# A fused attention and feed-forward block in new instruction orders, with the copies of v moved to VectorE

## What was changed

All four engines get a new order of the same steps. The waits of two steps change with it: `scan` no longer names all its waits in one form of the loop, and `centre` gets one more wait. The copy of v moves from ScalarE to VectorE. On VectorE the maximum over the raw feed-forward weights (`max_w`) now comes before the first `norm_k`. The lists are cut here to their beginnings and one stretch each.

```diff
@@ TensorE @@
             k_proj(0, 0)
+            v_proj(0, 0)
             sum_squares(0, 0)
-            v_proj(0, 0)
             q_proj(0, 0)
             k_proj(1, 1)
+            scores(0, 0, 1)
             sum_squares(1, 1)
-            scores(0, 0, 1)
+            scores(0, 0, 0)
             q_proj(1, 1)
+            v_proj(1, 1)
...
             gate(2, 0)
             up(2, 0)
-            pe.wait_ge(S["x_copied"], 3)
-            keep_warm(2, 4)
...
@@ ScalarE @@
-            def copy_v(g, p):
-                after(act, "v_proj", g + 1)
-                after(act, "scored0", g - 1)
-                after(act, "scored1", g - 1)
-                nc.scalar.copy(cols(v_sb, p), ps_v).then_inc(S["v_copied"], 1)
...
             root_k(0, 0)
-            copy_v(0, 0)
+            copy_q(0, 0)
+            exp_lam(0, 0)
             exp_gam(0, 0)
-            exp_lam(0, 0)
-            copy_q(0, 0)
...
@@ VectorE @@
+            def copy_v(g, p):
+                after(dve, "v_proj", g + 1)
+                after(dve, "scored0", g - 1)
+                after(dve, "scored1", g - 1)
+                v.tensor_copy(cols(v_sb, p), ps_v).then_inc(S["v_copied"], 1)
...
             def scan(g, p):
                 if isinstance(g, int):
                     after(dve, "marked", g)
                     after(dve, "gapped", g)
                     after(dve, "centred", g)
                 else:
-                    after(dve, "centred", g)
+                    after(dve, "gapped", g)
...
             def centre(g, p):
+                after(dve, "grow_done", g)
                 after(dve, "fall_done", g)
...
+            max_w()
             norm_k(0, 0)
-            max_w()
-            pad_w()
+            copy_v(0, 0)
+            mask(0, 0, 1)
             scan(0, 0)
             tail(0, 0)
             norm_k(1, 1)
-            mask(0, 0, 1)
+            copy_v(1, 1)
             middle(0, 0)
+            gaps(0, 0)
+            centre(0, 0)
             mark(0, 0)
-            centre(0, 0)
+            write(0, 0)
+            pad_w()
             invert_w()
...
@@ GpSimd @@
             grow_u(1, 1)
-            root_var(0, 0)
             sum_logs(3, 1)
             grow_u(2, 0)
-            quantise_w()
+            root_var(0, 0)
             sum_logs(4, 0)
+            grow_u(3, 1)
             root_var(1, 1)
-            grow_u(3, 1)
...
```

More of the change, by code:

```diff
@@ L574, in _ @@
             o_proj(0, 0)
+            q_proj(3, 1)
+            v_proj(3, 1)
             k_proj(4, 0)
-            q_proj(3, 1)
+            turn_u(1, 1)
             scores(2, 0, 0)
-            turn_u(1, 1)
             sum_squares(4, 0)
-            v_proj(3, 1)
             y_sums(1, 1)
+            q_proj(4, 0)
+            k_proj(5, 1)
+            o_proj(1, 1)
             scores(3, 1, 1)
-            q_proj(4, 0)
-            o_proj(1, 1)
-            k_proj(5, 1)
             turn_u(2, 0)
+            sum_squares(5, 1)
             scores(3, 1, 0)
-            sum_squares(5, 1)
-            v_proj(4, 0)
             y_sums(2, 0)
             q_proj(5, 1)
+            k_proj(6, 0)
+            v_proj(4, 0)
+            o_proj(2, 0)
             scores(4, 0, 1)
-            o_proj(2, 0)
-            k_proj(6, 0)
+            turn_u(3, 1)
             scores(4, 0, 0)
-            turn_u(3, 1)
+            y_sums(3, 1)
+            sum_squares(6, 0)
             v_proj(5, 1)
-            sum_squares(6, 0)
-            y_sums(3, 1)
+            o_proj(3, 1)
             scores(5, 1, 1)
             q_proj(6, 0)
-            o_proj(3, 1)
             k_proj(7, 1)
@@ L684, in _ @@
             turn_x(10, 0)
+            turn_h1(7, 1)
+            turn_h0(7, 1)
             gate(10, 0)
-            turn_h0(7, 1)
-            turn_h1(7, 1)
             up(10, 0)
+            down(7, 1)
             turn_x(11, 1)
-            down(7, 1)
+            turn_h1(8, 0)
+            turn_h0(8, 0)
             gate(11, 1)
-            turn_h0(8, 0)
-            turn_h1(8, 0)
             up(11, 1)
@@ L985, in _ @@
             log_ss(1, 1)
+            cross(0, 0, 1)
             root_k(1, 1)
+            copy_q(1, 1)
+            exp_lam(1, 1)
+            exp_rho(0, 0)
             exp_gam(1, 1)
[L988 to L991, removed]
             square_k(2, 0)
+            exp_anchor(0, 0)
+            exp_grow(0, 0)
             log_decay(1, 1)
-            exp_anchor(0, 0)
-            copy_v(1, 1)
-            exp_grow(0, 0)
-            cross(0, 0, 0)
@@ L998, in _ @@
-            log_ss(2, 0)
-            exp_fall(0, 0)
-            root_k(2, 0)
-            square_w()
[L1002 to L1011, removed]
+            log_ss(2, 0)
+            cross(1, 1, 1)
+            root_k(2, 0)
+            exp_fall(0, 0)
+            copy_q(2, 0)
@@ L1012, in _ @@
+            cross(0, 0, 0)
+            exp_gam(2, 0)
+            exp_lam(2, 0)
+            exp_rho(1, 1)
+            copy_u(0, 0)
+            log_decay(2, 0)
+            square_k(3, 1)
+            square_w()
             exp_grow(1, 1)
             log_ss(3, 1)
+            exp_anchor(1, 1)
+            exp_fall(1, 1)
             root_k(3, 1)
-            exp_fall(1, 1)
             exp_rho(2, 0)
+            cross(1, 1, 0)
+            cross(2, 0, 1)
             exp_gam(3, 1)
-            cross(1, 1, 0)
@@ L1035, in _ @@
-            copy_q(4, 0)
-            cross(3, 1, 1)
[L1037 to L1044, removed]
+            exp_rho(3, 1)
+            exp_fall(2, 0)
+            copy_q(4, 0)
+            exp_lam(4, 0)
+            exp_gam(4, 0)
+            log_decay(4, 0)
+            square_k(5, 1)
+            cross(2, 0, 0)
+            copy_u(2, 0)
@@ L1045, in _ @@
+            exp_grow(3, 1)
+            exp_anchor(3, 1)
+            log_ss(5, 1)
+            root_k(5, 1)
+            exp_rho(4, 0)
+            exp_fall(3, 1)
+            cross(3, 1, 1)
             cross(3, 1, 0)
-            exp_grow(3, 1)
-            exp_rho(4, 0)
+            exp_lam(5, 1)
+            exp_gam(5, 1)
             copy_q(5, 1)
-            exp_gam(5, 1)
-            exp_lam(5, 1)
-            cross(4, 0, 1)
             log_decay(5, 1)
+            exp_anchor(4, 0)
             square_k(6, 0)
@@ L1054, in _ @@
             copy_u(3, 1)
-            exp_anchor(4, 0)
+            exp_grow(4, 0)
+            cross(4, 0, 1)
             exp_fall(4, 0)
-            copy_v(5, 1)
-            square_x(0, 0)
             log_ss(6, 0)
-            exp_grow(4, 0)
             root_k(6, 0)
-            cross(4, 0, 0)
             exp_rho(5, 1)
             exp_lam(6, 0)
+            cross(4, 0, 0)
             exp_gam(6, 0)
+            log_decay(6, 0)
+            cross(5, 1, 1)
+            exp_grow(5, 1)
+            copy_u(4, 0)
@@ L1082, in _ @@
             exp_lam(7, 1)
             exp_gam(7, 1)
+            log_decay(7, 1)
+            cross(6, 0, 0)
+            cross(6, 0, 1)
             copy_u(5, 1)
-            log_decay(7, 1)
-            copy_v(7, 1)
-            exp_anchor(6, 0)
             exp_grow(6, 0)
-            cross(6, 0, 0)
+            copy_q(7, 1)
+            exp_rho(7, 1)
+            copy_gate_up()
+            cross(7, 1, 0)
             exp_fall(6, 0)
-            cross(7, 1, 1)
-            cross(7, 1, 0)
-            copy_gate_up()
@@ L1094, in _ @@
[L1094 to L1098, removed]
+            square_x(1, 1)
+            copy_x(0, 0)
+            exp_anchor(7, 1)
+            copy_u(6, 0)
+            exp_grow(7, 1)
+            exp_fall(7, 1)
+            silu_gate(0, 0)
+            cross(7, 1, 1)
             copy_down_weight()
-            exp_anchor(7, 1)
-            silu_gate(0, 0)
             copy_x(1, 1)
+            copy_u(7, 1)
@@ L1200, in _ @@
             copy_x(12, 0)
+            square_res(8, 0)
+            square_x(13, 1)
+            copy_h1(9, 1)
+            silu_gate(12, 0)
+            copy_h0(9, 1)
             norm_out(7, 1, 3)
-            copy_h1(9, 1)
-            copy_h0(9, 1)
-            square_x(13, 1)
-            silu_gate(12, 0)
             square_h(11, 1)
-            square_res(8, 0)
             base_h(11, 1)
+            copy_res(9, 1)
             copy_x(13, 1)
-            copy_res(9, 1)
+            norm_out(8, 0, 4)
+            square_x(14, 0)
             square_res(9, 1)
-            square_x(14, 0)
-            norm_out(8, 0, 4)
+            copy_h1(10, 0)
+            copy_h0(10, 0)
             silu_gate(13, 1)
-            copy_h0(10, 0)
-            copy_h1(10, 0)
             square_h(12, 0)
-            norm_out(9, 1, 4)
             copy_x(14, 0)
@@ L1662, in _ @@
             norm_k(1, 1)
-            mask(0, 0, 1)
+            copy_v(1, 1)
             middle(0, 0)
+            gaps(0, 0)
+            centre(0, 0)
             mark(0, 0)
-            centre(0, 0)
+            write(0, 0)
+            pad_w()
             invert_w()
-            write(0, 0)
-            gaps(0, 0)
-            norm_w()
```

(208 more changed lines are left out.)

226 lines of the change are left out of this document (102 added, 124 removed).

## The computation

```python
q, k, v = heads(Wq), heads(Wk), heads(Wv)
k = k / maximum(norm(k), 1e-12)
gamma, lam = sigmoid(Wg * k + bg), sigmoid(Wl * k + bl)
rho = (1.0 - lam) * gamma
# for every token t:
S = rho_col * S + (1.0 - rho_col) * (v_t outer k_t)
y_t = einsum('bhv,bhvk->bhk', q_t, S)
x = layernorm(x + y @ Wo.T)
h = silu(fp4_linear(x, w_gate)) * fp4_linear(x, w_up)
x = layernorm(x + fp4_linear(h, w_down))
```

## Where the time went without the edit

| | before |
|---|---|
| median of three runs | 204.31 us |
| the profiled execution, own time | 204.91 us |
| its span | 203.0 us |
| granted TensorE clock, mean | 0.986 |
| TensorE busy | 172.9 us (85%) |
| VectorE busy | 174.5 us (86%) |
| ScalarE busy | 163.7 us (81%) |
| GpSimd busy | 111.2 us (55%) |

### One profiled run, no edit

How to read it: one execution, slowest core, us unless ns; L and a number is a source line. 1 busy time by engine, 2 the same in 40 slices (tenths; PEclk the granted TensorE clock), 3 DMA queues, 4 the chain that set the end, 5 groups by cost and what they waited for, 6 DMA issues and landing times.

```text
span 203.0 us, 3904 instructions
## 1 busy us (share of the span) xinstructions
PE 172.9 (85%) x1041; PEld 115.0 (57%) x1043; DVE 174.5 (86%) x467; ACT 163.7 (81%) x362; POOL 111.2 (55%) x148
## 2 busy tenths in 40 slices
PE   7868878978998999889888888997999799997750
PEld 2223545554755668666446565775777576676640
DVE  1069779999999999999999999998999989989830
ACT  2488999958996999683554989997989989899990
POOL 0002515590718083661177589887788978594360
PEclk9999999999999999999999999999999999999995
DMA  6996000000000000000000001000000100000112
GB/s 178 381 300 165 0 5 2 0 0 0 3 0 2 5 0 2 3 0 2 0 0 3 0 0 55 27 2 26 26 0 27 31 26 27 26 3 27 52 32 61
DMA packets 7356, 7.61 MB, mean 37 GB/s; under 512 B 608, under 2 KB 5920, under 8 KB 7200
## 3 DMA queue, kind: packets, MB, share of 16 engines
q1 hardware_dynamic: 6624, 6.46, 10.3%
q10 hardware_dynamic: 704, 0.84, 1.4%
HBM read 5.20 MB, written 2.10 MB: 36 GB/s over the span
## 4 chain that ended last, share of the span: by engine, by line
DVE 27%; PE 24%; issue 17%; ACT 16%; POOL 13%; DVEq 1%; POOLq 0%; ACTq 0%
POOL h_round L2093 4%; POOL b_q L2100 3%; PE ps L482 3%; DVE x L1475 3%; PE ps L365 3%; DVE ps L1534 3%; PE ps L470 2%; PE ps L513 2%; ACT k_rn L780 2%; POOL rstd L2108 2%; DVE ps L1553 2%; DVE h_sum L1559 2%; PE ps L348 2%; PE ps L358 2%; PE ps L422 2%
## 5 line engine op out<-in xcount | busy, mean ns | idle before, releaser
L2057 POOL TENSOR_TENSOR log_inv<-log_gates 128x512 f32<-128x512 f32 x8 | 10.2, 1275 | 38.8 <-DVE cum L1398 38.8
L513 PE MATMUL ps<-wdT,hqT 128*128 128x130 f32 x180 | 25.9, 279 | 3.5 <-ACT hqT L894 2.4
L513 PEld LDWEIGHTS ps<-wdT,hqT 128*128 128x128 f32 x180 | 22.6, 190 | 7.3 <-ACT hqT L894 4.7
L2093 POOL TENSOR_TENSOR h_round<-h_magic,h_sum 128x704 f32<-128x704 f32 x14 | 23.7, 1695 | 5.5 <-DVE h_sum L1559 5.5
L470 PE MATMUL ps<-wgT,xqT 128*128 128x352 f32 x64 | 22.3, 471 | 3.6 <-ACT xqT L873 3.6
L482 PE MATMUL ps<-wuT,xqT 128*128 128x352 f32 x64 | 22.0, 466 | 0.4 <-DVE h_sum L1559 0.4
L2100 POOL TENSOR_TENSOR b_q<-h_round,block_scale 128x704 f32<-128x704 f32 x14 | 19.4, 1386 | 0.5
L2087 POOL TENSOR_TENSOR b_q<-x_round,block_scale 128x256 f32<-128x256 f32 x16 | 10.0, 622 | 16.5 <-DVE x_round L1528 16.5
L2065 POOL TENSOR_TENSOR u_sb<-wr,grow 128x256 f32<-128x256 f32 x16 | 11.6, 742 | 9.3 <-ACT grow L818 8.6
L878 ACT ACTIVATE silu<-ps 128x704 f32<-128x704 f32 x16 | 12.1, 754 | 4.8 <-PE ps L470 4.8
L470 PEld LDWEIGHTS ps<-wgT,xqT 128*128 128x128 f32 x64 | 10.9, 190 | 8.7 <-ACT xqT L873 5.3
(11 more groups left out here) (167 smaller groups left out, 522.6 us busy)
## 6 DMA issues: line engine op xcount, KB each, us to landing
out<-y_out SPq DMA_DIRECT2D x15, 128.0 KB, 1.8
xT<-x_by_feature SPq DMA_DIRECT2D x1, 1536.0 KB, 8.4
xT<-x_by_feature ACTq DMA_DIRECT2D x2, 256.0 KB, 4.8
wqkv<-w_qkv SPq DMA_DIRECT2D x1, 192.0 KB, 3.6
consts<-const SPq DMA_DIRECT2D x1, 192.0 KB, 4.0
w_raw<-w_down ACTq DMA_DIRECT2D x1, 176.0 KB, 4.5
w_raw<-w_up ACTq DMA_DIRECT2D x1, 128.0 KB, 4.2
w_raw<-w_gate SPq DMA_DIRECT2D x1, 128.0 KB, 5.1
```

The source lines that it names most:

```text
L513: pe.matmul(ps_dn[:, t, :], hqT[0:rows, p, t, c, :], wdT[0:rows, c, :], start=(c == 0), stop=False, skip_group_check=True)
L2093: gp.tensor_tensor(h_round[:, :], h_magic[:, :, :].rearrange("p t f -> p (t f)"), h_sum[:, :, :].rearrange("p t f -> p (t f)"), ALU.subtra ...
```

## Measured

Change in run time: +0.62%.

The kernel after takes 205.98 us (median of ten runs, 205.15 to 208.09) against 204.68 us for the kernel before (ten runs beside it, 203.91 to 205.88). The ratio is 1.0062 with a 95% interval of 1.0032 to 1.0092: it is slower by 0.6%, 1.3 us, where 1.6 us less had been forecast.

What follows compares the result with a forecast made beforehand. VectorE was taken to bound the kernel where the change acts. With 3.4 us added and 3.5 and 1.5 us taken away, the forecast was 1.6 us less: 202.7 us, range 199.0 to 206.0 us.

Steps and rivals of the forecast that it cites:

- copies of v added in the stretch where VectorE is full: VectorE, about 30 to 120 us: eight copies add 5.4 us, the first two or three fall into waits, 3.4 us land.
- 3.5 us won back: VectorE beside GpSimd: a new order keeps colliding steps apart and recovers 3.5 us of 5.7 us lost.
- 1.5 us of idle time filled: Pools of idle time filled early were to give another 1.5 us.
- The feed-forward order after 120 us: Feed-forward block after 120 us: the new order changes little, counted as nothing.
- the 1.7 us of ScalarE time: Early stretch, ScalarE full from 20 to 40 us: it gets 1.7 us of its time back.
- The four normalisations that had lost 2.4 us to GpSimd: VectorE at 40.10 us: 3.48 us beside GpSimd's additions and products, against 1.11 us at 76.67 us; 2.4 us lost.
- three tiny steps with 3.3 us: VectorE's gap, middle and first padding: single instances took 1.1 to 1.2 us instead of 0.15 us, 3.3 us lost.
- The route named for the other side: Collisions stay or are traded; 3.4 us stay in saturated VectorE, 1.5 us partly recovered: about 206.5 us; slower had chance 0.32.
- The weight maximum ahead of the first k: VectorE's start: the 1.35 us weight maximum moves into the 4.23 us wait before the first normalised k.

Runs made afterwards that it cites:

- the first experiments: The first four follow-ups (copies alone moved, copies back on ScalarE, TensorE filler, last 50 us in old orders), timed in turn with the kernel before, which took 205.1 us.

## Review

### Why the prediction was wrong

The forecast was 1.6 us less: 3.4 us for copies of v added in the stretch where VectorE is full, 3.5 us won back because VectorE steps would no longer meet GpSimd steps that hold them up, 1.5 us of idle time filled, and nothing for the orders behind 120 us. The kernel became 1.3 us slower, ratio 1.0062.

**The step that failed: "The feed-forward order after 120 us changes little, and I count nothing for it."** The main cause of the slower time that a run shows is the new order of the last 50 us. With the new orders kept up to about 150 us and the old ones put back behind it on all four engines, the kernel took 203.96 us against 205.1 us, ratio 0.996 (0.9934 to 0.9986): 1.0% or 2.1 us less than with the new tail. The diff showed changes in every engine's list there; most are moves by a few places, and that was taken for no change. In the profiles the new tail loses 1.4 us between VectorE's products for the token pairs 11 and 13 of the feed-forward block alone, at full clock: they are 13.4 us apart in the kernel after and 12.0 us both before and with the old tail. One move shows the mechanism. VectorE's rounding of x, which reads two tensors from SBUF, was put ahead of the large normalisation out of PSUM. It met GpSimd's 1.68 us rounding of h, at 163 us, and took 1.93 us instead of 0.42 us; ScalarE then waited 1.32 us for the normalisation and TensorE 1.84 us for a copy that ScalarE had queued behind it. In the old order the normalisation ran beside the same GpSimd step at its usual 0.90 us. With the ten VectorE steps around that place alone put back the ratio was 1.0016, and with only the last 25 us put back 1.0012, both with intervals of 0.3 to 0.4% to either side. The ten steps did not remove the hold-up but moved it to the step that adds up x (1.46 instead of 0.42 us). The split inside the tail is open.

**The head, all ahead of about 150 us, gained about what was forecast, when the clock let it.** The sum for all up to 120 us was 1.6 us of gain. In the kernel with the tail put back, whose profile has no half-clock stretch ahead of 197 us, VectorE reached the product of pair 8 at 139.47 us against 141.62 us before: 2.1 us ahead (2.3 us if counted from the first normalised k). The kernel after, with two such stretches, was 0.6 us ahead there (0.3 us so counted). Of the 2.1 us, 1.4 us were lost again near 157 us, where the new orders end and the old ones begin and VectorE waited 1.45 us for ScalarE. That the total is near does not confirm each term: no run separates the 1.5 us of filled idle time.

**The copies: size right, cost of the place not foreseen.** Eight copies of 676 ns are 5.4 us, as forecast. Moved alone, in the old orders, they made the kernel 2.6% (5.4 us) slower, where the 3.4 us in the full stretch would give 1.5%. That this equals the full length of the copies is a coincidence: up to the fourth of the eight groups they cost nothing, as the forecast had it, and from there to the first feed-forward product it lost 5.6 us, about the 3.4 us of copies and 2.7 us of new hold-ups (the normalisations at 40 us took 4.31 us instead of 3.48 us). With the new orders and the copies back on ScalarE the kernel was 2.0% slower than before, 1.3% slower than the kernel after. ScalarE is full from 20 to 50 us in the new orders (29.67 of 30 us), so the 1.7 us of ScalarE time that the forecast named beside its sum may be worth more than it said; but 2.0 us of that kernel's loss arise before 25 us, together with a half-clock stretch at 11 to 15 us, and what caused them is open.

**Collisions won back: 3.5 us forecast, about 3 us measured up to 92 us** (6.9 to 4.0 us of time above the median). The four normalisations that had lost 2.4 us to GpSimd lose nothing now. The forecast's other part, three tiny steps with 3.3 us, adds up to 3.1 us: they took 1.23, 1.21 and 1.09 us where their like take about 0.15 us. Over the whole kernel only 1.4 us are won back, since 1.5 us come anew at 163 us. The route named for the other side, collisions "only traded for others", is in part what came, though in the tail and not in the attention stage, so that its 206.5 us are near the measured time for another reason than the one given.

**The weight maximum ahead of the first k** was read rightly: it fills the early wait and delays nothing. The first k starts at 9.81 us, and at 9.66 to 10.30 us in four more kernels with the same order there, against 10.11 us before.

**TensorE's clock** was not in the sum. The profile after has two stretches of 3.4 us at 1.2 GHz instead of 2.4 GHz, near 74 and 105 us, behind TensorE waits of 1.55 and 1.33 us; the profile before has none until 197 us. Over ten runs the mean granted clock of the kernel after was 0.967 to 0.985, that of the kernel before, in 21 runs beside the first experiments, 0.981 to 0.995. The two stretches cost 2.0 us: four more profiled executions have the same order up to 141 us, and from the first k to the product of pair 8 the three with no early stretch took 129.2 us, the one with one stretch 130.4 us, the kernel after with its two 131.2 us, and the kernel before 131.5 us. Set beside the whole 1.3 us, the clock is thus a second cost, of the size of the tail's, and by these figures the head's gain could have paid for either but not for both. No run took it away in the kernel after. Filler products for TensorE in the two waits gave 1.0079 (1.005 to 1.0108), no gain, but the mean clock stayed at 0.978 against 0.977, with the stretches at 167 and 187 us instead, so that run says nothing of what a full clock is worth. At nearly equal mean clocks the two kernels take the same: the kernel after 205.2 to 205.7 us at 0.983 to 0.985 (three executions), the kernel before 205.3 to 205.7 us at 0.981 to 0.983 (eight of 21). The 0.6% therefore goes together with more time at half clock. The tail costs at an equal clock too: at 0.983 to 0.985 the kernel after took 205.2 to 205.7 us and the one with the old tail 203.6 to 204.7 us (four executions), 1.3 us less by the means. Executions at an equal mean can have their stretches in different places, so this is an estimate: of the tail's 2.1 us about 1.3 us by its order, and the rest with the clock. Why the new orders run more often at half clock is not shown. One difference is that the new order drops a wait and four filler products on TensorE, so the steps are not quite the same; putting them back, with the six others, did not raise the mean clock.

### What to carry to other kernels

A new schedule is several changes: cut it at a point where every engine has done the same steps, and run head and tail apart. Here the new head with the old tail was 0.4% faster than the kernel before and the new tail cost 1.0%, and the sum hid both. Compare the granted clock of all executions too, before a small difference is put down to an order. Behind a step that two engines compete for, look at what stands next in the list: a held-up step costs little if nobody waits for it, and much if the one behind it feeds two other engines.

A copy moved to the fullest engine is to be judged with the order that was made for it: moved alone it lost 2.6%, and taking it out of the new order lost 1.3%. Whether an order made for the copies on ScalarE would have done better still was not tried. Filler work ahead of two idle places did not secure the clock for the rest of the kernel.

### What the runs showed of the hardware

- Some VectorE steps that read two SBUF tensors, and some that read one SBUF tensor and scalars, took longer while GpSimd worked: 1.93 us instead of 0.42 us for the rounding of x beside a GpSimd step of 1.68 us, 0.97 us instead of 0.16 us for a step of four columns (the middle of group 1, counted from 0) beside one of 1.27 us. A step with an operand in PSUM ran beside the same GpSimd step at its usual 0.90 us. The Trainium skill, page "SBUF — State Buffer", section "Who interferes with whom", says that the later of the two waits for the whole instruction when VectorE has two SBUF inputs or runs in a two-port mode. By that rule, the traces agree: the rounding started 0.04 us behind GpSimd's step (162.93 against 162.89 us) and ended 0.29 us behind its end.
- The stretches at half clock ahead of 197 us were each 3.4 us long. Those in the kernels with the new orders and the copies on VectorE came behind TensorE waits of 1.3 to 1.8 us, but the same wait did not always bring one. The kernel after had them at 74 and 105 us, behind waits of 1.55 and 1.33 us; the kernel with the same order up to 150 us and the old tail had neither, behind waits of 1.54 and 1.33 us. Behind the wait of 1.84 us that ended at 168 us the clock of the kernel after stayed full; in the kernel with the filler it fell at 167 us behind the same wait (1.82 us). The Trainium skill, page "TensorE: Matmul & The Clock Gate", section "What's actually happening", says of the first rise of the clock that its place varies by 500 ns to either side and differs from run to run of the same kernel. Each kernel here was profiled once, so no trace repeats one; these traces differ by more than a shift, since stretches are there or not.
- While the clock was at half, the four gate products took 2.17 us (at 166 us, with the filler) and 2.02 us (at 104 us, kernel after) where they take 1.45 us at full clock. VectorE was busy 8.72 us from 100 to 110 us in the kernel after, against 9.95 us before.
